# Eight expert outputs gated in one VectorE operation and summed on GpSimd, GpSimd's large operations in pieces, value biases folded into the output bias

### Which function is being tuned?

```python
# a0 and a2: 16 heads of 8
v = heads(hidden_states @ Wv + bv)
ctx = jnp.einsum('bhqk,bhkd->bhqd', probs, v)
h = ctx @ Wo + bo + hidden_states
...
# g0: NK = 5 positions of each head, two neighbours each
sk = 0.5 * (w0 * _gather_pad0(Kh, i0) + w1 * _gather_pad0(Kh, i1))
sv = 0.5 * (w0 * _gather_pad0(Vh, i0) + w1 * _gather_pad0(Vh, i1))
scores = jnp.einsum('bhqd,bhqkd->bhqk', Qh / math.sqrt(HD), sk)
attn = jax.nn.softmax(scores, axis=-1)
ctx = jnp.einsum('bhqk,bhqkd->bhqd', attn, sv)
...
# f1: eight experts, comb is zero for all but two of them
y = jnp.einsum('bsd,edf->bsef', x, expert_W) + expert_b
out = jnp.einsum('bsef,bse->bsf', y, comb) / K
```

### What was edited?

- The value biases of `a0` and `a2` are no longer added to the values by VectorE. Since the probabilities of a row sum to one, the bias times `Wo` is added to the output bias once, ahead of the tiles (`w_bx`, `w_bv`, `w_bvc`, `w_bo`, `w_boc`). ScalarE copies the values out of PSUM.
- `f1_mix` is one VectorE multiplication of all eight expert outputs (128x1024) by their gates; a new step `f1_sum` on GpSimd adds the eight parts and x in five operations.
- `a0_sub`, `a2_sub`, `g0_products` and `g0_weigh` are cut so that each step is four GpSimd instructions. `g0_weigh` writes its products with the ten to be summed side by side, and `g0_sum` reads them so.
- The factor 0.5 of the samples goes into the hat weights, and one small VectorE operation of `g0_weights` falls away.
- The steps named `w_` share one semaphore for each engine. `COST`, `LEAD` and `DEFER` have new values, so the order of the steps on every engine is another one.

```diff
-    steps += [(f"{l}_v", PE, v_needs, f"M {l}_v"), (f"{l}_vc", ACTE if wide else DVE, [f"{l}_v"]),
+    steps += [(f"{l}_v", PE, v_needs, f"M {l}_v"), (f"{l}_vc", ACTE, [f"{l}_v"]),
...
-    ("f1_add", DVE, ["f1_o", "f1_mix"]), ("f1_rstd", POOL, ["f1_add"]), ("f1_x", ACTE, ["f1_rstd"]),
+    ("f1_sum", POOL, ["f1_mix"]), ("f1_add", DVE, ["f1_o", "f1_sum"]), ("f1_rstd", POOL, ["f1_add"]), ("f1_x", ACTE, ["f1_rstd"]),
...
+    for n in range(2):
+        put("w_bx", n, POOL, [("w_half", 0)])
+        put("w_bv", n, PE, [("w_bx", n)], "M w_bv")
+        put("w_bvc", n, ACTE, [("w_bv", n)])
+        put("w_bo", n, PE, [("w_bvc", n)], "M w_bo")
+        put("w_boc", n, DVE, [("w_bo", n)])
...
-LEAD = 3211
+LEAD = 5107
...
-        sums = [w[:, 0:2 * D].rearrange("p (i d) -> p i d", i=2) for w in probs]
+        gated = [w.rearrange("p (e d) -> p e d", e=E) for w in probs]
...
+                def values_bias(n):
+
+                    pe.wait_ge(*done("w_bx", n))
+                    pe.wait_ge(*emptied("w_bv", n))
+                    ps, full = slot("w_bv", n), filled("w_bv", n)[0]
+                    pe.matmul(ps[:, 0:1], bias_by_channel[n], half2[:, 0:1], start=True, stop=True).then_inc(full, 1)
+
+                def output_bias(n):
+                    pe.wait_ge(*done("w_bvc", n))
+                    pe.wait_ge(*emptied("w_bo", n))
+                    ps, full = slot("w_bo", n), filled("w_bo", n)[0]
+                    pe.matmul(ps[:, 0:D], bias_columns[n], W[("a0_wo", "a2_wo")[n]], start=True, stop=True).then_inc(full, 1)
...
-                def values_wide(t):
+                def values(l, t):
+                    heads, d = heads_of[l]
                     act.wait_ge(*done("w_zero", 0))
-                    act.wait_ge(*filled("a1_v", t))
-                    ps = slot("a1_v", t)
+                    act.wait_ge(*filled(f"{l}_v", t))
+                    ps = slot(f"{l}_v", t)
                     for p, r in on_partition_halves():
-                        src = ps[r, 0:4 * S].rearrange("p (b n d) -> p b n d", b=2, d=D32)
-                        ins = act.copy(v32[t][r, :, :, p, 0:D32], src)
-                    ins.then_inc(did["a1_vc"], 1)
+                        src = ps[r, 0:heads * d].rearrange("p (b n d) -> p b n d", b=2, d=d)
+                        ins = act.copy(v_of[l][t][r, :, :, p, 0:d], src)
+                    ins.then_inc(did[f"{l}_vc"], 1)
+
+                def values_bias(n):
+                    act.wait_ge(*filled("w_bv", n))
+                    act.copy(bias_columns[n], slot("w_bv", n)[:, 0:1].broadcast_to([P, P])).then_inc(did["w_bvc"], 1)
...
-                    act.activation(hat[t], dist[t].rearrange("p e (n h) -> p n e h", h=2), ACT.Relu, scale=-1.0,
-                                   bias=1.0).then_inc(did["g0_hat"], 1)
+                    act.activation(hat[t], dist[t].rearrange("p e (n h) -> p n e h", h=2), ACT.Relu, scale=-0.5,
+                                   bias=phalf[:, :]).then_inc(did["g0_hat"], 1)
...
-                    act.activation(small[t], small[t], ACT.Exp, scale=0.5 * R8).then_inc(did["g0_exp"], 1)
+                    act.activation(small[t], small[t], ACT.Exp, scale=R8).then_inc(did["g0_exp"], 1)
...
-                def values(l, t):
-                    heads, d = heads_of[l]
-                    dve.wait_ge(*done("w_zero", 0))
-                    dve.wait_ge(*filled(f"{l}_v", t))
-                    ps = slot(f"{l}_v", t)
-                    weights(dve, pack_of[l])
-                    v, n = v_of[l][t], heads // 2
-                    for p, r in on_partition_halves():
-                        src = ps[r, 0:2 * n * d].rearrange("p (b n d) -> p b n d", b=2, n=n)
-                        bias = spread(W[f"bc_{l}_bv"][r, :].rearrange("p (n d) -> p n d", n=n), 1, 2)
-                        ins = dve.tensor_tensor(v[r, :, :, p, 0:d], src, bias, ALU.add)
-                    ins.then_inc(did[f"{l}_vc"], 1)
+                def output_bias(n):
+                    dve.wait_ge(*filled("w_bo", n))
+                    total = W[("bc_a0_bo", "bc_a2_bo")[n]]
+                    dve.tensor_tensor(total, total, slot("w_bo", n)[:, 0:D], ALU.add).then_inc(did["w_boc"], 1)
...
-                    last = [0, 0]
-                    for e in range(E):
-                        i = e % 2
-                        if e == 1:
-                            ins = dve.tensor_scalar(sums[t][:, 1, :], y[:, 1, :], gates[t][:, 1:2], None, ALU.mult)
-                        else:
-                            if e > 1:
-                                dve.wait_ge(dve_step, last[i])
-                            ins = dve.scalar_tensor_tensor(out=sums[t][:, i, :], in0=y[:, e, :], scalar=gates[t][:, e:e + 1],
-                                                           in1=sums[t][:, i, :] if e > 1 else x[t], op0=ALU.mult, op1=ALU.add)
-                        if e < E - 2:
-                            steps[0] += 1
-                            last[i] = steps[0]
-                            ins.then_inc(dve_step, 1)
-                    steps[0] += 1
-                    ins.then_inc(dve_step, 1)
-                    dve.wait_ge(dve_step, steps[0])
-                    dve.tensor_tensor(hbuf[t], sums[t][:, 0, :], sums[t][:, 1, :], ALU.add).then_inc(did["f1_mix"], 1)
+                    dve.tensor_tensor(gated[t], y, spread(gates[t], 2, D), ALU.mult).then_inc(did["f1_mix"], 1)
...
-                    link(dve.tensor_scalar(rmax[t], rmax[t], 2.0, None, ALU.mult))
...
-                                      bigp[t].rearrange("p (n k w) -> p n w k", n=HP, k=2 * NK), AX,
+                                      bigp[t].rearrange("p (n w k) -> p n w k", n=HP, k=2 * NK), AX,
...
+                def biases_by_channel(n):
+
+                    l = ("a0", "a2")[n]
+                    weights(pool, pack_of[l])
+                    weights(pool, 0)
+                    for p in range(2):
+                        ins = pool.tensor_scalar(bias_by_channel[n].rearrange("p (n h d) -> p n h d", h=2, d=D8)[:, :, p, :],
+                                                 W[f"bc_{l}_bv"].rearrange("p (n d) -> p n d", d=D8), ident[:, S * p:S * p + 1],
+                                                 None, ALU.mult)
+                    ins.then_inc(did["w_bx"], 1)
...
-                    pool.tensor_tensor(by_head, by_head, spread(rmax[t], 2, S), ALU.subtract).then_inc(did[f"{l}_sub"], 1)
+                    for at in quarters(H16):
+                        ins = pool.tensor_tensor(by_head[:, at], by_head[:, at], spread(rmax[t][:, at], 2, S), ALU.subtract)
+                    ins.then_inc(did[f"{l}_sub"], 1)
 
                 def key_products(t):
                     for n in range(HP):
                         pool.wait_ge(*done(f"g0_samc{n}", t))
                     pool.wait_ge(*done("g0_qc", t))
+                    kin, dst, by_query = (samp[t].rearrange("p (n k h) w -> p n k h w", n=HP, h=2),
+                                          bigp[t].rearrange("p (n k h d) -> p n k h d", n=HP, h=2, d=D8),
+                                          q_tok[t].rearrange("p (n h d) -> p n h d", n=HP, h=2))
                     for h in range(2):
-                        kin = samp[t].rearrange("p (n k h) w -> p n k h w", n=HP, h=2)[:, :, :, h, 0:D8]
-                        q4 = spread(q_tok[t].rearrange("p (n h d) -> p n h d", n=HP, h=2)[:, :, h, :], 2, 2 * NK)
-                        dst = bigp[t].rearrange("p (n k h d) -> p n k h d", n=HP, h=2, d=D8)[:, :, :, h, :]
-                        ins = pool.tensor_tensor(dst, kin, q4, ALU.mult)
+                        for n in (slice(0, HP // 2), slice(HP // 2, HP)):
+                            ins = pool.tensor_tensor(dst[:, n, :, h, :], kin[:, n, :, h, 0:D8],
+                                                     spread(by_query[:, n, h, :], 2, 2 * NK), ALU.mult)
                     ins.then_inc(did["g0_products"], 1)
 
                 def weigh_values(t):
+
                     pool.wait_ge(*done("g0_weights", t))
-                    pool.tensor_tensor(bigp[t].rearrange("p (n d) -> p n d", d=D8), samp[t][:, :, D8:2 * D8], spread(wts[t], 2, D8),
-                                       ALU.mult).then_inc(did["g0_weigh"], 1)
+                    vin, dst, weight = (samp[t].rearrange("p (n k h) w -> p n k h w", n=HP, h=2),
+                                        bigp[t].rearrange("p (n h d k) -> p n k h d", n=HP, h=2, d=D8),
+                                        wts[t].rearrange("p (n k h) -> p n k h", n=HP, h=2))
+                    for h in range(2):
+                        for n in (slice(0, HP // 2), slice(HP // 2, HP)):
+                            ins = pool.tensor_tensor(dst[:, n, :, h, :], vin[:, n, :, h, D8:2 * D8],
+                                                     spread(weight[:, n, :, h], 3, D8), ALU.mult)
+                    ins.then_inc(did["g0_weigh"], 1)
+
+                def sum_experts(t):
+
```

(77 more changed lines are left out.)

### What does the profiler show before the change?

One profiled execution on the slowest core, in us unless ns is written; L12 is line 12 of the kernel. 1 busy time (PEld: TensorE's weight loads), 2 busy tenths in 40 slices (PEclk: granted clock), 3 DMA queues, 4 the chain that ended last, 5 costly groups with the idle time before them and its releaser, 6 DMA issues.

```text
span 361.9 us, 13410 instructions; the slowest of 8 cores (355.9 to 362.4 us)
## 1 busy us (share of the span) xinstructions
PE 299.0 (83%) x5239; PEld 234.6 (65%) x5239; DVE 295.6 (82%) x837; ACT 230.7 (64%) x590; POOL 184.6 (51%) x345
## 2 busy tenths in 40 slices
PE   2987999997988983887888879988998997988592
PEld 2675665776877761776767868967785775654340
DVE  2553459888889899969857899999999998999995
ACT  2253567768887645586768859868987574645221
POOL 2692028472457295324708273685376362766353
PEclk9998999999998795599969999999999998969956
DMA  5134300002010010100101200000000000000000
GB/s 152 59 114 158 113 5 2 2 12 66 16 48 4 2 47 12 34 5 11 39 3 45 48 2 4 3 2 3 2 2 2 4 0 2 10 1 9 7 15 22
DMA packets 11094, 9.78 MB, mean 27 GB/s; under 512 B 1145, under 2 KB 10441, under 8 KB 10906
## 3 DMA queue, kind: packets, MB, share of 16 engines
q1 hardware_dynamic: 11034, 8.94, 8.7%
HBM read 5.29 MB, written 0.52 MB: 16 GB/s over the span
## 4 chain that ended last, share of the span: by engine, by line
DVE 44%; PE 34%; issue 11%; ACT 4%; DMA 4%; SPq 2%; POOL 0%; POOLq 0%; DVEq 0%; ACTq 0%
PE banks L989 6%; PE banks L743 5%; DVE slab L1518 4%; DVE stat L1455 3%; PE banks L974 3%; PE banks L859 3%; DMA arena<-arena 2%; PE banks L886 2%; DVE slab L1427 2%; DVE hbuf L1465 2%; DVE rmax L1432 2%; PE banks L869 2%; SPq L655 2%; PE banks L756 2%; DVE mix L1565 2%
## 5 line engine op out<-in xcount | busy, mean ns | idle before, releaser
L1242 ACT ACTIVATE arena<-banks 128x512 bf16<-128x512 f32 x80 | 44.9, 616 | 7.7 <-PE banks L974 4.3
L1751 POOL TENSOR_SCALAR rstd<-mv 128x1 f32<-128x1 f32 x56 | 12.4, 222 | 69.3 <-DVE mv L1456 67.4
L989 PE MATMUL banks<-arena 128*64 128x64 bf16 x1920 | 40.8, 202 | 6.7 <-issue 4.9
L989 PEld LDWEIGHTS banks<-arena 128*64 128x64 bf16 x1920 | 37.2, 117 | 11.0 <-issue 9.1
L1189 ACT ACTIVATE x<-hbuf,mv,rstd 128x128 f32<-128x128 f32 x48 | 23.9, 498 | 21.0 <-POOL mv L1756 20.8
L1762 POOL TENSOR_TENSOR slab<-slab,rmax 128x1024 f32<-128x1024 f32 x16 | 30.4, 1903 | 10.8 <-DVE rmax L1432 10.8
L1752 POOL TENSOR_TENSOR rstd<-rstd,mhalf 128x1 f32<-128x1 f32 x56 | 31.6, 565 | 4.7
L1248 ACT COPY slab<-banks 128x320 f32<-128x320 f32 x64 | 26.5, 434 | 10.8 <-PE banks L989 10.0
L1772 POOL TENSOR_TENSOR arena<-slab,hbuf 128x640 f32<-128x640 f32 x16 | 24.2, 1534 | 14.1 <-ACT slab L1248 13.0
L974 PE MATMUL banks<-arena,spread 81*128 81x128 f16 x320 | 27.7, 227 | 4.2 <-DVE slab L1414 1.5
L1185 ACT COPY slab<-banks 128x512 f32<-128x512 f32 x40 | 22.9, 588 | 11.1 <-PE banks L869 10.9
(11 more groups left out here) (237 smaller groups left out, 799.3 us busy)
## 6 DMA issues: line engine op xcount, KB each, us to landing
arena<-arena SPq DMA_DIRECT2D x16, 96.0 KB
arena<-arena SPq DMA_DIRECT2D x16, 94.5 KB
pack<-in_pack SPq DMA_DIRECT2D x1, 1378.0 KB, 7.3
pack<-in_pack SPq DMA_DIRECT2D x1, 969.0 KB, 6.1
pack<-in_pack SPq DMA_DIRECT2D x1, 568.5 KB, 7.0
x<-in_x SPq DMA_DIRECT2D x1, 512.0 KB, 5.4
slab<-in_ctx SPq DMA_DIRECT2D x1, 512.0 KB, 6.8
out<-x SPq DMA_DIRECT2D x8, 64.0 KB, 1.5
```

Source lines behind the costliest of these rows:

```text
L989: mm = pe.matmul(ps[b * S:(b + 1) * S, k * 64:(k + 1) * 64], onehot[t][:, n % 4 * NK + k, b * S:(b + 1) * S], rhs, start=(part == 0), stop ...
L1242: act.activation(onehot[t][:, at:at + 4, :].rearrange("p n q -> p (n q)"), ps, ACT.Relu).then_inc(did[f"g0_hot{u}"], 1)
```

### What were the times without the change?

| | before |
|---|---|
| median of 3 executions | 367.3 us (364.35 to 376.8) |
| the profiled execution | 364.62 us, span of the slowest core 362.4 us |
| spans of the 8 cores | 355.9 to 362.4 us |
| granted TensorE clock, by core | 0.918 to 0.935 |
| TensorE busy | 299.0 us (83%) |
| VectorE (DVE) busy | 295.6 us (82%) |
| ScalarE (ACT) busy | 230.7 us (64%) |
| GpSimd (POOL) busy | 184.6 us (51%) |

### What was expected?

VectorE was taken to lead, TensorE close behind. Of 26 us saved on VectorE, its 44% chain share counted 11.5 us; less 0.9 us for a longer last tile, 10.6 us off the 367 us median gave 356.5 us, range 346 to 367.

### What happened to the run time?

New time over old: 0.947, so faster.

| | before | after |
|---|---|---|
| median | 368.0 us (364.35 to 376.8, 4 executions) | 347.61 us (346.74 to 347.69, 4 executions) |
| ratio to the kernel before | 1 | 0.947, 95% interval 0.940 to 0.955: faster |
| profiled execution, span of the slowest core | 364.62 us, 362.4 us | 347.69 us, 345.8 us |
| granted TensorE clock, by core | 0.918 to 0.935 | 0.929 to 0.951 |
| TensorE, VectorE, ScalarE, GpSimd busy, us | 299, 296, 231, 185 | 294, 258, 240, 224 |

The ratio leaves out executions in which cores took longer at a lower granted clock, as in the one of 376.8 us, and so is not the quotient of the two medians.

The account below looks back on a forecast made before the run.

Parts of the forecast that it names:

- The direction: Whole kernel: faster by over 2% at 0.62, within 2% at 0.29, slower at 0.09.
- less work on VectorE: VectorE's gated operations and add, sample sum and value biases: together 26 us less of 295, of which 11.5 us counted.
- the sample sum: VectorE's strided sum of weighted products: 2335 ns should come near 1473 ns with products written in summing order, 6.9 us saved.
- the expert sum: VectorE's eight gated operations and add, 19.8 us, become one 128x1024 operation a tile, 9.8 us: 10.0 us saved.
- 88 more pieces add an estimated 18 us: GpSimd (POOL) operations cut into pieces: about 0.2 us fixed cost for each operation, 18 us more work in all.
- the value biases: Value biases of a0 and a2 go from VectorE to ScalarE, which has room at 64% busy: 9.1 us off VectorE.
- the chain's VectorE share, 44%: VectorE's part of the chain that ended last, applied to all 26 us saved, so 11.5 us counted.
- VectorE leads: Whole kernel: VectorE 82% busy and 44% of the chain, TensorE close behind at 83% and 34%.
- POOL stays below the others: GpSimd's busy time goes from 185 to about 224 us and remains under that of the other engines.
- the additions: GpSimd's eight-part expert sum, three operations of 256 columns and two of 128: 2.7 us a tile, 21.6 us in all.
- The new order of steps is taken as neutral: Changed order of steps in the kernel: counted as neither gain nor loss.

### Why was the prediction right, and where it was short?

- The main cause of the outcome is the cutting of GpSimd's large operations into pieces. Some VectorE operations that start while a GpSimd operation runs end only when that one has ended. In the kernel before, a VectorE operation of 8 columns that takes 167 ns at its median took 1877 ns beside a GpSimd subtraction of 1902 ns, ending 0.03 us behind it. With the cuts alone put into the kernel before, VectorE's busy time fell from 295 to 282 us and the kernel took 0.967 of its time (355.1 us, 365.9 beside it); with the cuts alone taken out of the kernel after, VectorE rose from 258 to 271 us and the kernel from 347.6 to 359.9 us.
- These holds are not one odd case. In the kernel before, 19 VectorE operations began beside a running GpSimd operation, ended within 0.15 us of its end and were 19.5 us longer together than the shortest of their groups; with the cuts alone it was 10.5 us, in the kernel after 11.5 us. More than half of the held time is still there.
- The direction was right: the prediction had 356.5 us, in a range of 346 to 367, and 347.6 was measured. It had the gain at 10.6 us; it was 20 us. Half was missing.
- That the time fell inside the range, near its lower end, is in part luck. What the prediction priced, less work on VectorE, was to bring 11.5 us. Undone one at a time, the sample sum's layout and the expert sum cost 2.3 us and nothing; some 4 us more came only when both and the cuts were undone together; and the rest of the change, with the biases, was then worth about 1 us. The cuts, which it did not credit, brought 11 to 12 us.
- The step that failed was the cuts. The prediction counted them only as a cost, "88 more pieces add an estimated 18 us" to GpSimd, and gave them nothing on VectorE. They did cost GpSimd time, 12 to 13 us and not 18, for the pieces follow each other closely: a step of 1024 columns is 1.9 us in one operation and 2.3 us in four. But they gave VectorE 13 us, and most of that came through: 12 us in one direction, 11 in the other. The sign could be read before: of eight like operations at least four took 231 ns or less and one 2001, and mean durations of 678, 466 and 446 ns for operations on 8 columns stood in the list of VectorE's groups. A mean far above the median of a group is the mark of it.
- The other terms of VectorE's sum were right in size. The sample sum saves 6.9 us as predicted (1473 ns for 2335), the value biases 9.1, the expert sum 11.2 (10.0 predicted). Their worth was not. The prediction gave each us the chain's VectorE share, 44%, and read from it that VectorE leads. That share is of one core; on the slowest core of the same execution VectorE has 39% and TensorE 41%. Undoing the sum's layout alone cost 2.3 us of 6.9, undoing the expert sum alone nothing of 8, while the held time was worth eight to nine tenths. One share for all terms was a guess that no row carried.
- "POOL stays below the others" was right for the busy time (223.5 us, 224 predicted) and wrong for the last 80 us, where much of the chain runs through GpSimd: the five additions take three times 0.725 and two times 0.457 us a tile, 3.1 us for the 2.7 predicted, and the four subtractions of a step 2.3 us for 1.9. This is why moving the expert sum off VectorE brought nothing in the end: with it back on VectorE the kernel took 346.9 us. The busy time came out right because its misses cancel: the pieces were put 5 us too high, the additions 3 us too low, and the 2 us for preparing the folded biases were left out.
- "The new order of steps is taken as neutral" holds only in part. With the cuts, the expert sum and the layout all undone in the new order, the kernel took 0.997 of the kernel before, so order and folded biases bring about 1 us there. But with the old stagger between tiles and the old bias of every step the new work took 408.7 us. How the 1 us divides between folded biases and order was not tried, nor which of the three cut steps gives most.
- TensorE, whose work hardly changed, is busy 294 us for 299, at a granted clock of 0.929 to 0.951 for 0.918 to 0.935. No run separates what this adds to the gain of 20 us.

### What carries over to other kernels?

Before changing a busy VectorE's own work, look at the spread of its tiny operations: if some take as long as a GpSimd operation beside them, cut that GpSimd operation into pieces, at about 0.15 us of GpSimd's time for each further piece here, and expect about half of the held time back (19.5 us fell to 10.5 here). A piece of work moved from the engine that sets the end to a slower one is worth only what that one has free in the same stretch, so read the stretch (here the last 80 us) and not the page's share. Where the order of instructions is fixed ahead, fit it again after the work has changed.

### What did the runs show of the hardware?

The price of cutting was steady: 88 further pieces in the kernel before added 13.0 us to GpSimd's busy time, 0.15 us each. The mean durations say more than that, because the records of consecutive GpSimd pieces overlap: a piece of 256 columns is recorded at 615 ns, but eight in a row took 4.57 us on the chain, 0.57 us each, against 1.90 us for 1024 columns in one operation, so 0.13 us for each further piece.

Which VectorE operations are held shows in the kernel before. Counted are those that began inside a GpSimd operation with at least 0.3 us of it left beyond their own usual duration. Of 20 TENSOR_SCALAR and SCALAR_TENSOR_TENSOR operations on SBUF alone 16 were held, by up to 2.0 us. Of 57 operations that read `banks` none took over 0.04 us longer than the shortest of its group, and of 6 reductions on SBUF none over 0.03 us.

What a hold takes is set by the length of GpSimd's operation, and more cuts also mean more short holds: the median of an 8-column operation rose from 231 to 309 ns in the kernel after while its longest fell from 2001 to 388. GpSimd operations of equal width differ by their operands: an addition of 128x256 on two parts of `slab` is recorded at 725 ns, the multiplication with a broadcast operand at 612 ns and the subtraction of the maxima at 615 ns.
